# The way of the last stage's first two tiles, placed inside the last group of attention

**Profile.** The page is one execution under the profiler, slowest core; times in us unless marked ns, Lnnn a source line. Parts: engine busy times, 40 slices in busy tenths (PEclk is TensorE's granted clock), DMA queues, the critical chain, the costliest instruction groups (busy, mean ns, idle before and its releaser), DMA issues.

```text
span 570.8 us, 12014 instructions
## 1 busy us (share of the span) xinstructions
PE 537.9 (94%) x4372; PEld 291.2 (51%) x4372; DVE 315.6 (55%) x1087; ACT 388.8 (68%) x670; POOL 170.6 (30%) x352
## 2 busy tenths in 40 slices
PE   4999999999997999999999999999958999999997
PEld 3667886566663222222222222222126887888886
DVE  3787886468888432222313131418045788777783
ACT  1002210488877999999999999999917556666553
POOL 5525440367776100000000000000044445555430
PEclk9999999999998999999999999999967999999999
DMA  7939002810000000030000000300000000000000
GB/s 179 216 96 277 3 6 9 32 35 2 2 1 2 1 2 1 0 115 2 1 1 1 1 2 1 93 1 2 1 1 0 23 22 11 11 22 22 22 22 22
DMA packets 10662, 18.09 MB, mean 32 GB/s; under 512 B 2154, under 2 KB 8747, under 8 KB 10316
## 3 DMA queue, kind: packets, MB, share of 16 engines
q1 hardware_dynamic: 10604, 17.32, 13.7%
HBM read 14.29 MB, written 2.36 MB: 29 GB/s over the span
## 4 chain that ended last, share of the span: by engine, by line
PE 35%; ACT 30%; issue 18%; DVE 13%; POOL 3%; DMA 0%; ACTq 0%; SPq 0%; DVEq 0%; POOLq 0%
ACT arena L862 24%; PE ps L1323 4%; PE ps L948 4%; PE ps L1334 3%; PE ps L934 3%; PE ps L1126 2%; PE ps L950 2%; PE ps L976 2%; ACT arena L905 2%; PE ps L1199 2%; ACT arena L908 2%; DVE arena L1728 1%; PE ps L1213 1%; PE ps L1055 1%; PE ps L961 1%
## 5 line engine op out<-in xcount | busy, mean ns | idle before, releaser
L862 ACT ACTIVATE arena<-ps 128x1024 f32<-128x1024 f32 x256 | 234.9, 1308 | 0.4 <-PE ps L1199 0.4
L1213 PE MATMUL ps<-arena,v_op 128*32 128x512 f32 x1024 | 137.0, 608 | 0.6 <-ACT arena L862 0.5
L1199 PE MATMUL ps<-arena 64*128 64x512 f16 x512 | 86.4, 387 | 6.7 <-DVE qkn L1521 0.7
L1199 PEld LDWEIGHTS ps<-arena 64*128 64x128 f16 x512 | 21.0, 93 | 101.6 <-ACT arena L862 94.5
L1588 DVE COPY o_acc<-ps 128x512 f32<-128x512 f32 x16 | 11.0, 691 | 99.5 <-PE ps L1213 99.5
L1323 PE MATMUL ps<-arena 128*128 128x256 f16 x432 | 59.1, 278 | 3.4 <-DVE arena L1729 2.8
L1334 PE MATMUL ps<-arena 128*128 128x288 f16 x288 | 56.5, 286 | 0.0
L905 ACT ACTIVATE arena<-ps,b_sb 128x256 f32<-128x256 f32 x72 | 33.5, 465 | 32.2 <-PE ps L1324 32.2
L630 POOL COPY v_op<-v_all 128x576 f32 (+1 forms) x8 | 5.4, 671 | 166.4 <-PE ps L1213 166.4
L1733 DVE TENSOR_TENSOR arena<-arena 128x256 f16<-128x256 f32 x72 | 38.9, 562 | 25.6 <-ACT arena L908 24.8
L1323 PEld LDWEIGHTS ps<-arena 128*128 128x128 f16 x432 | 42.2, 99 | 12.1 <-issue 3.2
(11 more groups left out here) (227 smaller groups left out, 969.3 us busy)
## 6 DMA issues: line engine op xcount, KB each, us to landing
arena<-in_W_fold SPq DMA_DIRECT2D x1, 2304.0 KB, 17.6
x_sb<-in_x SPq DMA_DIRECT2D x2, 1152.0 KB, 11.0
out<-arena SPq DMA_DIRECT2D x16, 144.0 KB, 1.8
arena<-in_w_mod SPq DMA_DIRECT2D x1, 1944.0 KB, 26.8
qkn<-in_w SPq DMA_DIRECT2D x1, 1296.0 KB, 6.3
qkn<-in_x_t SPq DMA_DIRECT2D x1, 1152.0 KB, 7.7
v_all<-in_x_t SPq DMA_DIRECT2D x1, 1152.0 KB, 7.7
qkn<-in_w SPq DMA_DIRECT2D x1, 1152.0 KB, 5.7
```

The lines of the kernel that those rows point to most:

```text
L862: act.activation(prob[:, u % 8, :], ps[:, slot:slot + 2, :].rearrange("p a q -> p (a q)"), ACT.Exp, scale=HD ** -0.5).then_inc(exp_done, 1)
L1199: mm = pe.matmul(ps[:, 2 * (n % SLOTS) + e, :], qk_op[rows, 1 - g % 2, 1, h, P128 * kt:P128 * kt + P128], qk_op[rows, 1 - g % 2, 0, h, 512 ...
L1213: mm = pe.matmul(ps[32 * h:32 * h + 32, PV, :], v_op[:, g % 2, kt, h, :], prob[:, (2 * w + h // 2) % 8, 512 * (h % 2):512 * (h % 2) + 512] ...
```

**Old kernel.**

| | before |
|---|---|
| median of 3 runs, us | 575.07 (573.06 to 575.7) |
| profiled execution: its own time, us | 572.65 |
| its span in the profile, us | 570.8 |
| mean granted TensorE clock, share of full speed | 0.981 |
| TensorE matmul busy, us (share) | 537.9 (94%) |
| ScalarE busy | 388.8 (68%) |
| VectorE busy | 315.6 (55%) |
| GpSimd busy | 170.6 (30%) |
| exponentials, ScalarE, line 862: busy, count | 234.9, 256 |

**Reference program.**

```python
o = jnp.einsum('bhqk,bhkd->bhqd', attn, v)                     # attn: softmax over keys, 16 heads of 18
o = o.transpose(0, 2, 1, 3).reshape(B, N, H) @ w_proj + b_proj
x = x + g_msa[:, None, :] * o
xn2 = _ln(x) * (1 + sc_mlp[:, None, :]) + sh_mlp[:, None, :]   # _ln: layer norm over 288
h = jax.nn.gelu(xn2 @ w1 + b1, approximate=True)
x = x + g_mlp[:, None, :] * (h @ w2 + b2)
```

**Change tried.** For the first two tiles, the copies of `o_tok` into rows are made by GpSimd as soon as the four groups of the first batch are divided. In the last group TensorE does six pieces, after steps 4, 6, 8, 9, 11 and 13: it turns each tile's o, projects it, and turns the normalised rows, all through the one PSUM bank `CHAIN`. VectorE reads that bank: it makes the split operands, the residual, the statistics, the modulation (ScalarE did the modulation before) and the last splits. The split of the MLP's weights (`split_mlp`) moves on VectorE from the last group to the end of the group before. The first turn of the last group's own o goes into its step 15, and its division ahead of the second read. The buffers of this way leave `arena1`, which holds the exponentials, for `arena2`. The later tiles keep their functions, with `gated` now written straight into `x_cur`.

```diff
--- before
+++ after
...
+FIRST_PIECES = {4: ("turn_o", 0), 6: ("turn_o", 1), 8: ("project", 0), 9: ("project", 1), 11: ("turn_x", 0), 13: ("turn_x", 1)}
...
-        xn2T = c_mem(3, CH)
-        oT2 = c_mem(2, 3, P128)
-        oT2_h = c_mem(3 * P128).bitcast(F16).rearrange("p (j c t) -> p j c t", j=2, c=3)
-        oT2_l = c_mem(2 * P128).bitcast(F16).rearrange("p (j c t) -> p j c t", j=2, c=2)
         x_gb2, gated2, y_out = (c_mem(2, H) for _ in range(3))
...
         o_row = arena2[:, 4096:4096 + 2 * TRIPLE].rearrange("p (j f) -> p j f", j=2)
-        gated = c_mem(H)
+        oT2 = arena2[:, 4800:4800 + 2 * 3 * P128].rearrange("p (j c t) -> p j c t", j=2, c=3)
+        oT2_h = arena2[:, 5568:5952].bitcast(F16).rearrange("p (j c t) -> p j c t", j=2, c=3)
+        oT2_l = arena2[:, 2944:3200].bitcast(F16).rearrange("p (j c t) -> p j c t", j=2, c=2)
+        xn2T = arena2[:, 3200:3200 + 3 * CH].rearrange("p (c t) -> p c t", c=3)
...
+            sp.wait_ge(wproj_split, 3)
+            sp.dma_start(wp_h[BIAS.start + 1:BIAS.stop, 2, :], bias_low[BIAS.start:BIAS.start + 1, :]).then_inc(bias_moved, 16)
+
             where_shifted(sp, lambda: sp.wait_ge(row_done, ROW_TILES))
 
...
-            sp.wait_ge(wproj_split, 3)
-            sp.dma_start(wp_h[BIAS.start + 1:BIAS.stop, 2, :], bias_low[BIAS.start:BIAS.start + 1, :]).then_inc(bias_moved, 16)
...
-            where(pool, False, lambda: pool.wait_ge(o_ready, GROUPS))
-            where_shifted(pool, lambda: pool.wait_ge(row_done, ROW_TILES))
+                for j in range(2):
+                    pool.wait_ge(s.vector, first_step("mean", j))
+                    pool.tensor_tensor(var_eps[:, j:j + 1], mean_var[:, j, 1:2], eps_layer[:, :], ALU.add).then_inc(s.gpsimd, 1)
+                    pool.wait_ge(s.gpsimd, 4 + (2 * j + 1))
+                    pool.tensor_tensor(rstd[:, j:j + 1], var_eps[:, j:j + 1], neg_half[:, 0:1], ALU.pow).then_inc(s.gpsimd, 1)
...
+            def shifted_rows():
+
+                pool.wait_ge(row_done, ROW_TILES)
+                first_rows(redo)
+
+            pool.wait_ge(o_ready, 2 * (GROUPS // B))
             pool.wait_ge(t_psum, 2 * HP * GROUPS)
-            for j in range(2):
-                c_inputs(j, j, 0)
-            for j in range(2):
-                c_low(j, j)
-            pool.wait_ge(o_ready, 2 * GROUPS)
-            for j in range(2):
-                c_rstd(j, j)
+            first_rows(first)
+            where_shifted(pool, shifted_rows)
             for j in range(2):
                 c_inputs(2 + j, j, 0)
...
+            def first_piece(kind, j, s=first):
+
+                if kind == "turn_o":
+                    pe.wait_ge(s.gpsimd, 2 * j + 2)
+                    if j == 1:
+                        pe.wait_ge(s.vector, first_step("low", 0))
+                    ins = turn_row(CHAIN, o_row[:, j, :])
+                elif kind == "project":
+                    pe.wait_ge(s.vector, first_step("low", 1) if j == 0 else first_step("gated", 0))
+                    ins = project(CHAIN, j)
+                else:
+                    pe.wait_ge(s.vector, first_step("rows", j) if j == 0 else first_step("modulated", 0))
+                    ins = turn_row(CHAIN, xn_c[:, j, :])
+                ins.then_inc(s.turned, 1)
...
+                    if g + 1 == GROUPS and v in FIRST_PIECES:
+                        kind, j = FIRST_PIECES[v]
+                        if v == 4:
+                            pe.wait_ge(o_ready, 2 * g)
+                        if kind == "project" and j == 0:
+                            pe.wait_ge(wproj_split, 3)
+                            pe.wait_ge(bias_moved, 16)
+                            pe.wait_ge(ones_set, 2)
+                        first_piece(kind, j)
+                    if g + 1 == GROUPS and v == 15:
+                        pe.wait_ge(first.vector, first_step("modulated", 1))
+                        turn_o(g, 0)
             for w in range(16 - PV_LAG, 16):
                 weigh_v(GROUPS - 1, w)
-            for i in range(2):
-                wait(pe, o_ready, 2 * GROUPS - 2 + i)
-                turn_o(GROUPS - 1, i)
+            pe.wait_ge(o_ready, 2 * GROUPS - 1)
+            turn_o(GROUPS - 1, 1)
             pe.wait_ge(exp_done, 32 * GROUPS)
...
+                for v in FIRST_PIECES:
+                    first_piece(*FIRST_PIECES[v], redo)
+                pe.wait_ge(redo.vector, len(FIRST_STEPS))
...
-            pe.wait_ge(wproj_split, 3)
-            pe.wait_ge(bias_moved, 16)
-            for step in (c_turn_o, c_project):
-                for j in range(2):
-                    step(j, j, True)
-            for j in range(2):
-                c_turn_x(j, j, True)
             pe.wait_ge(w_split, 6)
+            pe.wait_ge(first.vector, len(FIRST_STEPS))
...
-                else:
-                    dve.wait_ge(vop_ready, GROUPS)
-                    where(dve, False, split_mlp)
...
+                if g + 1 == GROUPS:
+                    dve.wait_ge(s_ready, 32 * g)
+                    first_operands(first)
+                    first_residual(first, 0)
                 read_output(g, 0)
                 if g + 1 < GROUPS:
                     for a in range(2):
                         read_operands(g + 1, 1, a, CHAIN)
+                else:
+                    first_residual(first, 1)
+                    first_splits(first)
+                if g + 2 == GROUPS:
+                    dve.wait_ge(vop_ready, GROUPS)
+                    where(dve, False, split_mlp)
...
+            def first_operands(s):
+
+                low = slice(2 * REM, 3 * REM)
+                for j in range(2):
+                    dve.wait_ge(s.turned, first_turned("turn_o", j))
+                    turned = ps[:, CHAIN, 0:2 * P128].rearrange("p (c k) -> p c k", k=P128)
+                    rest = ps[:, CHAIN, 2 * P128:3 * P128]
+                    dve.tensor_copy(oT2_h[0:PARTS * REM, j, 2, :], rest[0:PARTS * REM, :]).then_inc(s.vector, 1)
+                    dve.tensor_copy(oT2_h[:, j, 0:2, :], turned).then_inc(s.vector, 1)
+                    dve.wait_ge(s.vector, first_step("cast", j))
+                    dve.tensor_tensor(oT2_h[low, j, 2, :], rest[low, :], oT2_h[low, j, 2, :], ALU.subtract)
+                    dve.tensor_tensor(oT2_l[:, j, :, :], turned, oT2_h[:, j, 0:2, :], ALU.subtract).then_inc(s.vector, 1)
+
+            def first_residual(s, j):
...
+                dve.scalar_tensor_tensor(out=x_cur[:, j, :], in0=ps[:, CHAIN, 0:H], scalar=1.0 / W_SCALE, in1=gate[:, 0, 0, :],
+                                         op0=ALU.mult, op1=ALU.mult).then_inc(s.vector, 1)
+                dve.wait_ge(s.vector, first_step("gated", j))
+                dve.tensor_tensor(x_cur[:, j, :], x_cur[:, j, :], tile_of(j), ALU.add).then_inc(s.vector, 1)
+                dve.wait_ge(s.vector, first_step("x", j))
+                dve.bn_stats(stats[:, j, :], x_cur[:, j, :]).then_inc(s.vector, 1)
+                dve.wait_ge(s.vector, first_step("stats", j))
+                dve.bn_aggr(mean_var[:, j, :], stats[:, j, :]).then_inc(s.vector, 1)
...
+                for j in range(2):
+                    dve.wait_ge(s.gpsimd, 4 + (2 * j + 2))
+                    normalised_rows(j).then_inc(s.vector, 1)
+                low = slice(2 * REM, 3 * REM)
+                for j in range(2):
+                    cols = slice(P128 * j, P128 * j + P128)
+                    dve.wait_ge(s.turned, first_turned("turn_x", j))
+                    for c in range(3):
+                        rows = P128 if c < 2 else PARTS * REM
+                        ins = dve.tensor_scalar(xn2T[0:rows, c, cols], ps[0:rows, CHAIN, P128 * c:P128 * c + P128],
+                                                mod_cols[0:rows, 3, c, 0:1], mod_cols[0:rows, 2, c, 0:1], ALU.mult, ALU.add)
+                    ins.then_inc(s.vector, 1)
+                    dve.wait_ge(s.vector, first_step("modulated", j))
+                    dve.tensor_copy(xn2_h[0:PARTS * REM, 2, cols], xn2T[0:PARTS * REM, 2, cols]).then_inc(s.vector, 1)
+                    dve.tensor_copy(xn2_h[:, 0:2, cols], xn2T[:, 0:2, cols]).then_inc(s.vector, 1)
+                    dve.wait_ge(s.vector, first_step("split", j))
+                    dve.tensor_tensor(xn2_h[low, 2, cols], xn2T[low, 2, cols], xn2_h[low, 2, cols], ALU.subtract)
+                    dve.tensor_tensor(xn2_l[:, :, cols], xn2T[:, 0:2, cols], xn2_h[:, 0:2, cols], ALU.subtract).then_inc(s.vector, 1)
...
             dve.wait_ge(kg_ready, NT)
             dve.wait_ge(gate_loaded, 16 * 4)
             for g in range(GROUPS):
                 group_b(g)
+            divide_output(GROUPS - 1, 0)
             read_output(GROUPS - 1, 1)
-            for i in range(2):
-                divide_output(GROUPS - 1, i)
+            divide_output(GROUPS - 1, 1)
...
```

More of the change, by code:

```diff
@@ L12 @@
+from collections import namedtuple
 from contextlib import ExitStack
@@ L64, with first_step, first_turned @@
 C_BANKS = ((0, 1, 2), (0, 2, 1))
```

(156 more changed lines are left out.)

38 lines of the change are left out of this document (15 added, 23 removed).

**Estimate beforehand.** The prediction took attention to be bound by ScalarE's exponentials, with a serial chain of waits after it. Its terms, 15.4 + 2.0 - 1.0 = 16.4 us gained, gave 558.7 us, range 556.0 to 562.0.

**Effect.** The edit saved 2.2% of the run time.

The changed kernel takes 561.0 us in the median (560.05 to 561.45, 4 runs) against 574.07 us (572.91 to 575.7, 4 runs): a ratio of 0.9775, 95% interval 0.9755 to 0.9796, or 13.1 us less. The profiled execution took 561.45 us, with a span of 559.7 us.

A forecast was written before the change was run, and what follows sets the result against it.

The forecast's parts named there:

- first term: Between attention and the last stage: taking the first two tiles' serial chain out of the end gains 15.4 us.
- the way: First two tiles' chain after attention, from turning o to the split: moving it ahead of attention's end gains 15.4 us.
- the price in the last group: In attention's last group: added pieces may cost ScalarE 0.7 us and the weights' split another 0.3, together 1.0 us.
- the first chunk: At the start of the last stage: 19.22 us against 17.18 for the next; a clock that holds gains 2.0 us.
- The way to the other side: In attention's last group: TensorE waits out the chain and starves ScalarE, 15.4 us come back, about 577 us; slower 0.02.
- TensorE's room: In attention's last group: TensorE's steps take 1.55 us against ScalarE's 1.84, leaving 4.6 us in 16 steps, less 1.2.
- with no sparse stretch the clock should hold: At the start of the last stage: the clock, granted at 0.50 after the sparse stretch, should hold, giving 2.0 us.

**Why the prediction was right, and where its terms were off.**

**The main cause of the outcome** is that the serial way of the first two tiles no longer stands between attention and the last stage. From the end of the last weighing to the first product of the last stage it took 17.6 us before and 2.4 us after. With only the last third of the way (the turns of the normalised rows, modulation, splits) put back behind attention, that stretch took 7.9 us and the kernel 566.36 us, where the changed kernel takes 561.0 us; TensorE then stood 1.1, 1.6 and 1.9 us waiting for VectorE. The prediction's first term, 15.4 us, was 15.2 us. TensorE's last turn of attention still waits 0.91 us, now for VectorE's read in place of its division (0.88 us), but the turn ahead of it has moved into the group.

The forecast of 558.7 us, with a range of 556.0 to 562.0, missed the 561.0 us by 2.3 us. In the traces 13.3 us were gained of a forecast 16.4: all three terms, the way, the price in the last group and the first chunk, came out worse than forecast, by 0.2, 1.1 and 1.7 us. Part of the hit is luck: the forecast was subtracted from 575.07 us, the median of the kernel before at that time, and beside the changed kernel it took 574.07.

**The way to the other side**, TensorE waiting out the chain inside the group, did not happen. From 391.5 to 418.5 us its groups show no idle time ahead of any piece: the distance of the pieces, some 3.5 us from turn to turn (395.23 to 398.77) and 2.5 us between the two projections (402.32 to 404.82), is more than VectorE needs for what the next piece waits for: 1.4 us for one set of operands, 0.5 us for the read of a projection.

**The price inside the last group** was put at 1.0 us and is 2.1 us. Both of its terms were named, but each was too small.
- The split of the MLP's weights was to cost 0.3 us and costs 1.3: with its last 3 us of work cut to memsets, attention's last weighing came 1.3 us earlier. In the changed kernel it runs until VectorE's read of o starts at 389.75 us, 1.6 us after the weighing whose result that read takes; the next weighing needs the same PSUM bank, and the program lets it start only when VectorE has read it. The prediction named this delay and sized it at a quarter of what it is.
- TensorE's pieces were to cost 0.7 us and cost 1.1: with each cut to one instruction, the last weighing came 1.1 us earlier. The prediction counted TensorE's room, 4.6 us in 16 steps, over the whole group and took the pieces to stand two steps apart; but the two projections stand in adjacent steps (8 and 9), and the cost falls in the first part: ScalarE lost its time up to 406 us, in the steps with two turns and two projections. Taking the later two pieces out of the group made attention no shorter (30.3 us both ways): behind 406 us ScalarE sets the pace (12 exponentials in 11.10 us, hardly more than the 0.92 us each of the kernel before), and pieces are free.

**The first chunk** was to gain 2.0 us and gained 0.3. The step that failed is "with no sparse stretch the clock should hold": a sparse stretch of 2.4 us stayed behind the last weighing (a read by VectorE, a turn, and 0.9 us of issue), and the granted clock was 0.50 from about 421.1 to 424.5 us. And a cost was overlooked: the load of ScalarE's table for the gelu, 1.28 us, came to stand behind the first product (422.45 us, where it ran 1.6 us ahead of it before). In the program before the change other activations stood between ScalarE's wait for the modulation columns and its wait for the gelu's product; with them gone, both waits meet at the gelu. That the load then holds one of them is inferred: with the wait for the modulation columns moved far ahead, the load started at 415.44 us, right behind the last exponential. The two effects overlap, as the first chunk's time in five profiles shows (the 18.36 us are from the runs with the split shortened and with the pieces shortened, the 17.01 us from the one with the wait moved and 0.9 us of TensorE's idle time filled):

| first chunk, us | clock fell to 0.50 | clock held |
|---|---|---|
| table load behind the first product | 18.92 | 18.36 and 18.36 |
| table load ahead of it | 18.49 | 17.01 |

Taking away one of them gives 0.4 or 0.6 us, both together 1.9 us, which is what the prediction expected from the clock alone. At the half clock the gelus wait for products (0.78 us with ScalarE's wait moved alone); with a late load and the full clock TensorE waits for ScalarE (1.01 us with the split shortened).

The Trainium skill ("ScalarE: Activation LUTs", section "What ACT_TABLE_LOAD costs") gives about 1283 ns for the load, and the trace agrees with 1.28 us. It adds about 1380 ns of drain; here the gelu starts 0.02 us behind the load, and with the wait for the modulation columns moved the load starts at 415.44, within 0.1 us of the end of the last exponential, so no such drain is seen in these traces.

What stays open: whether the clock falls there is not the same in each profile. It fell in the changed kernel, with ScalarE's wait moved alone, and with the last two pieces put back (0.50 for 6.8 us, first chunk 19.09 us), and it held with the weights' split shortened and with the pieces shortened, with the same idle time behind attention. In the run that filled 0.9 us of that time it held as well; one profile does not show that the filling did it. At the start of attention, where these runs change nothing in TensorE's work, the granted clock fell too (0.50 from 182.2 to 185.6 us in the changed kernel), but not in the filled run nor in the one with the pieces shortened: so executions differ in this without any edit at the place.

**What to carry to other kernels.**

A serial way between two stages can be hidden in the last part of the stage before, if each piece stands further from the next than the other engines need for it; here 15.2 of 17.6 us went, at a price of 2.1 us in that stage. Count the room for the pieces step by step, not over the whole stage: the engine that sets the pace lost 1.1 us to the first four pieces and next to nothing to the last two. When work moves, look at what had been hidden where it left and what it holds back where it goes: here a table load had run inside the wait that went away, and the weights' split, moved a group earlier, held back the release of a PSUM bank.

**What the runs showed of the hardware that was not expected.**

- A table load can stand behind a product that only the activation after it needs. With two waits of ScalarE in front of that activation the load started at 422.45 us, 0.08 us behind the product's end; with one of the two moved away it started at 415.44 us, 4.6 us ahead of the activation.
- The granted clock fell to 0.50 after only 2.4 us in which TensorE was busy for 0.67 us, and not in every profile. The Trainium skill ("TensorE: Matmul & The Clock Gate", section "What's actually happening") says that activity releases the throttle; the rise to 1.00 by 425 us in the changed kernel, with TensorE fully busy from 421.4 us, agrees.
- What lies ahead of the change differs between executions: from the start to the first turn of o in the last group it took 385.95 us in the profile before and 388.15 after. The 2.2 us arose between 115.6 and 120.9 us, where the same products started twice as far apart, 0.24 us and not 0.12. The busy times by stretch, first after and then before (TensorE's busy time and count come first behind the length, the granted clock stands third from the end):

```profile
115.60:120.90 5.30, 5.30 (x34) 3.58 (x31) 1.51 (x4) 2.77 (x9) 2.73 (x7) 1.00 0.28 75
```

```profile
115.60:120.90 5.30, 5.30 (x54) 3.99 (x52) 3.05 (x8) 5.00 (x15) 2.83 (x7) 1.00 0.26 76
```

The 1.00 of both rows is no reading here: the first record of the granted clock in the trace stands at 115.51 us before and at 120.71 us after, and time ahead of it counts as 1.00, in the mean clocks too. In both traces the distance of the products halves at that first record, at 1.00, and half of the 5.2 us between the two records is 2.6 us, close to the 2.2. So TensorE most likely ran at the lower level (1.2 GHz) up to there, later in the profile after than in the one before; no record shows that level itself. A comparison of spans alone would have given 11.1 us for a change that is worth 13.
